# Gate exponential as a power on GpSimd, with score banks, value bias and zero matmuls changed

## The chip, the cores and the metric

The kernel runs on one core of one Trainium2 chip. The metric is the device time of one execution in microseconds (us). A core has five engines that run their own queues in order and meet only at semaphores: TensorE (PE in the profile; its weight loads are PEld), VectorE (DVE), ScalarE (ACT), GpSimd (POOL) and SyncE (SP), which here only issues transfers.

## The reference

A small network of three parts, on x of shape (4, 64, 16, 16), all in float32. Image `b` has 256 positions of 64 channels.

```python
# part 1: attention over the 256 positions of an image, one head
q, k, v = Wq x + bq, Wk x + bk, Wv x + bv
x = gamma * (v @ softmax(q.T k).T) + x
# part 2: layer norm over channels, attention with 4 heads of 16, residual
t = x as tokens (4, 256, 64)
t = t + attention(norm(t))          # weights = softmax(q k / 4), out = weights @ (norm(t) Wv + bv)
# part 3: layer norm, gate over 8 experts, the two best kept, residual
n = norm(t)
probs = softmax(n @ gate_w + gate_b)
cw = probs where among the two largest, else 0
t = t + sum over e of cw[e] * (gelu(n @ W1[e] + b1[e]) @ W2[e] + b2[e])
```

## The kernel before

Everything stays on the chip between the loads at the start and two stores at the end. Each of the four images goes through parts 1 and 2 in steps of its own; part 3 works on two halves of two images each (512 tokens, `hf` 0 and 1).

What each engine does, and in which order, is written out by hand in the table `ORDER` (line 60): for each engine a list of steps with an index, as `cross:4`. Each step is a function that waits for the semaphores it needs, issues its instructions and signals. No scheduler moves anything, so a step that waits holds up all that stands behind it on its engine.

The steps that matter here:

- `heat` (TensorE, line 863): one 128x512 bf16 matmul of a zero tile into `bank_o`, whose result nobody reads. 34 of them stand in the order; six more (`WARM`) run at the very start.
- `cross:n` (TensorE, line 732), n from 0 to 10: for n below 8 the scores of image n // 2 and head pair n % 2 into `s_banks` (four PSUM banks' worth together with `st_banks`); for n of 3 and more also the transposed, shifted scores of index n - 3 into `st_banks`. VectorE's `scores0` and `scores1` (line 494) take row maxima from `s_banks`, TensorE's and VectorE's `shift` bring them into the queries, and ScalarE's `softmax0` and `softmax1` (line 368) take the exponential from `st_banks`.
- `projv` and `v2`: the values of image b. VectorE's `v2_out` (line 487) copies them from PSUM and adds the bias `bv`.
- `mix`, `ocopy`, `attend`, `t2`: the weighted values, their division by the sums, and VectorE's residual add (line 517), which adds `t1`.
- `stat0`, `stat1` (GpSimd, line 277): 1 / sqrt(variance + eps) as a power with exponent -0.5, a 128x2 instruction, after an add.
- `gshift` and `gpick` (VectorE, lines 525 and 535): the gate. `gshift` gives `d`, the logits minus their maximum, 32 numbers a row. ScalarE's `gshift` (line 381) makes `ex`, their exponential. `gpick` ranks the logits by three VectorE instructions (`ahead`, `beaten`, `rank`), then waits for `ex` and makes `cw`.
- `gweights`, `spread`, `cwb`: `cw` transposed (TensorE), masked (ScalarE, `cwm`), split (VectorE, `cwt`), spread over the partitions and copied.
- `up`, `down`, `scale`: the experts; ScalarE's `up` (line 391) is the Gelu. `ysum` (GpSimd) and `ybase`, `ythird`, `yend` (VectorE) add the experts up.

ScalarE keeps one table of functions at a time: Exp is loaded at the start, and a load stands ahead of the first Gelu and wherever Exp and Gelu change. Identity and copies need none.

Of the kernel before, what the change touches and what calls it, by code (L numbers as in the profile page):

```python
# [52 lines left out]
B_END = B_TIE + E * E  # L53
# [8 lines left out]
        heat:0 qk:0 v1:0 logits:0 heat:0 qk:1 v1:1 probs:0 heat:0 heat:0 probs:1 heat:0 values:0 logits:1  # L62
        values:1 heat:0 heat:0 heat:0 heat:0 heat:0 probs:2 xn0:0 heat:0 heat:0 projv:0 proj:0 values:2 cross:0
        xn0:1 heat:0 heat:0 proj:1 cross:1 xn0:2 probs:3 heat:0 heat:0 heat:0 shift:0 cross:2 values:3 heat:0
        cross:3 proj:2 projv:1 heat:0 heat:0 shift:1 cross:4 heat:0 heat:0 heat:0 heat:0 xn0:3 cross:5 projv:2
        proj:3 mix:0 cross:6 heat:0 heat:0 shift:2 attend:0 mix:1 cross:7 heat:0 attend:1 projv:3 cross:8 heat:0
        shift:3 heat:0 heat:0 heat:0 xn1:0 cross:9 heat:0 xn1:1 mix:2 glogits:0 cross:10 up:0 mix:3 attend:2
        gweights:0 up:1 attend:3 spread:0 up:2 heat:0 xn1:2 up:3 spread:1 heat:0 xn1:3 down:0 glogits:1 ystart:0
        up:4 down:1 down:2 gweights:1 up:5 down:3 spread:2 down:4 down:5 up:6 ystart:1 spread:3 up:7 down:6
        down:7""",  # L70
    "scalar": """
        q1:0 expo:0 expo:1 probs:0 q1:1 probs:1 expo:2 xn0:0 probs:2 expo:3 q2:0 k2:0 xn0:1 q2:1 k2:1 xn0:2
        probs:3 softmax0:0 k2:2 q2:2 softmax1:0 xn0:3 softmax0:1 q2:3 k2:3 ocopy:0 softmax1:1 ocopy:1 softmax0:2
        softmax1:2 xn1:0 xn1:1 softmax0:3 ocopy:2 gshift:0 softmax1:3 up:0 ocopy:3 gweights:0 up:1 up:2 up:3
        cwb:0 up:4 cwb:1 xn1:2 up:5 up:6 up:7 xn1:3 cwb:2 cwb:3 gshift:1 up:8 gweights:1 up:9 up:10 up:11 cwb:4
        cwb:5 up:12 up:13 cwb:6 cwb:7 up:14 up:15""",
    "vector": """
        k1:0 v1:0 logits:0 logits:1 k1:1 v1:1 values:0 stat0:0 aggr0:0 logits:2 values:1 xn0:0 stat0:1 logits:3
        aggr0:1 v2:0 xn0:1 values:2 stat0:2 aggr0:2 scores0:0 xn0:2 scores1:0 shift:0 scores0:1 values:3 stat0:3
        aggr0:3 scores1:1 v2:1 shift:1 xn0:3 scores0:2 scores1:2 v2:2 scores0:3 shift:2 attend:0 t2:0 stat1:0  # L80
        aggr1:0 scores1:3 attend:1 v2:3 t2:1 stat1:1 xn1:0 aggr1:1 shift:3 xn1:1 gshift:0 gpick:0 attend:2 t2:2
        stat1:2 gweights:0 aggr1:2 attend:3 t2:3 stat1:3 xn1:2 aggr1:3 xn1:3 scale:0 gshift:1 gpick:1 scale:1
        scale:2 gweights:1 scale:3 ybase:0 scale:4 scale:5 yend:0 ybase:1 scale:6 ythird:1 scale:7 yend:1""",
# [23 lines left out]
def program(nc, xp_d, xt_d, vecs, rowv_d, wqk_d, wv_d, ident_d, w_attn, w1_d, w2_d, sel_d, b2_d, out):  # L107
    with ExitStack() as ctx:
        def sb(name, shape, dt=F32):
            return ctx.enter_context(nc.sbuf_tensor(name, shape, dt))  # L110
# [305 lines left out]
        def _(dve):  # L416
# [70 lines left out]
            def v2_out(b):  # L487
                if fresh(v2_mm, b + 1):
                    dve.wait_ge(v2_mm, b + 1)
                nc.vector.tensor_tensor(v2[:, b, :, :, 0:DH], bank_misc[:, 0:T * C].rearrange("p (t h c) -> p t h c", t=T, h=H),  # L490
                                        rowv[:, B_V2:B_GB].rearrange("p (h c) -> p h c", h=H).unsqueeze(1).to_broadcast([P, T, H, DH]),
                                        ALU.add).then_inc(v2_ready, 1)

# [467 lines left out]
```

## Time and profile before

| | us |
|---|---|
| median of 3 runs (77.55 to 78.11) | 77.74 |
| the profiled execution | 78.09 |
| its span, first to last instruction | 76.3 |

| engine | busy us | share of the span | instructions |
|---|---|---|---|
| TensorE | 69.7 | 91% | 516 |
| TensorE weight loads | 40.9 | 54% | 516 |
| VectorE | 46.7 | 61% | 141 |
| ScalarE | 41.8 | 55% | 74 |
| GpSimd | 17.8 | 23% | 36 |

Times in the trace count from the start of the span. A row of a time line reads: start, duration, engine, line of the kernel, operation, output<-inputs, shapes, count; in brackets how long the engine sat idle before it and what ended that. Matmuls overlap, and their ends are modelled, so a group's busy time is more than the time its instructions add to the queue. In the chain of work that ended last each piece stands with its start, its length, its engine and line. In a table by stretch each engine has its busy time and, in brackets, its instructions that began there, and PEclk is TensorE's granted clock as a share of full speed.

### The profile page before, as it was taken

The page shows a single profiled execution, that of the slowest core. Times are in us where ns is not written, and L with a number is a line of the kernel's source. Part 1 is how long each engine was busy: PE and PEld are TensorE (multiplying, and loading weights), DVE is VectorE, ACT ScalarE, POOL GpSimd, SP SyncE. Part 2 cuts the span into 40 slices and gives each one's busy share as a digit, 9 for nine tenths or more (in the row PEclk, how much of TensorE's full clock was granted, in tenths as well). Part 3 has the DMA queues.
Part 4 walks back from the last instruction along what each step waited for, and adds up shares of the span by engine and source line. Part 5 has one row for each costly group of instructions (what it writes and reads, how often), then busy time and mean ns, then how long its engine had stood idle before and what let it go on. Part 6 is the DMA issues. An engine that isn't in the chain of part 4 may idle for free.

```text
span 76.3 us, 1389 instructions
## 1 busy us (share of the span) xinstructions
PE 69.7 (91%) x516; PEld 40.9 (54%) x516; DVE 46.7 (61%) x141; ACT 41.8 (55%) x74; POOL 17.8 (23%) x36
## 2 busy tenths in 40 slices
PE   3999999999999999899999999999999999999700
PEld 1387887768475675465457556364356444544200
DVE  1004826856965797652779733948535983896980
ACT  1520490466153044756525626999999989539400
POOL 7334240431400040000013310004310049346000
PEclk9999999999999999999999999999999999999995
DMA  0799500000000000000000000000000000001002
GB/s 1 203 279 295 204 13 0 0 0 0 9 0 0 4 0 0 0 9 0 0 0 0 0 0 9 4 0 0 0 0 0 0 0 9 0 0 41 27 0 69
DMA packets 2166, 2.24 MB, mean 29 GB/s; under 512 B 368, under 2 KB 1648, under 8 KB 2160
## 3 DMA queue, kind: packets, MB, share of 16 engines
q1 hardware_dynamic: 1872, 1.96, 8.5%
q10 hardware_dynamic: 288, 0.20, 0.8%
q8 instruction: 4, 0.07, 0.3%
q14 instruction: 2, 0.02, 0.1%
HBM read 1.90 MB, written 0.26 MB: 28 GB/s over the span
## 4 chain that ended last, share of the span: by engine, by line
PE 65%; DVE 18%; POOL 6%; issue 3%; ACT 3%; POOLq 1%; DVEq 0%
PE s_banks L752 11%; PE bank L867 8%; PE bank L772 5%; PE st_banks L754 5%; DVE ye L572 4%; PE bank L684 4%; PE bank L873 4%; POOL ysum L302 4%; DVE nm_pad L502 3%; PE bank L694 3%; PE s_banks L660 3%; PE bank L705 3%; ACT p2t L374 3%; PE bank L716 3%; PE st_banks L673 2%
## 5 line engine op out<-in xcount | busy, mean ns | idle before, releaser
L374 ACT ACTIVATE p2t<-st_banks 128x1024 f32<-128x1024 f32 x8 | 8.2, 1025 | 9.4 <-PE st_banks L754 9.4
L502 DVE TENSOR_REDUCE nm_pad<-s_banks 128x4 f32<-128x1024 f32 x8 | 9.8, 1222 | 5.0 <-PE s_banks L752 5.0
L867 PE MATMUL bank<-warm 128*128 128x512 bf16 x34 | 10.6, 389 | 0.0
L284 POOL TENSOR_SCALAR var_eps<-mv 128x2 f32<-128x2 f32 x8 | 1.8, 223 | 36.1 <-DVE mv L475 36.1
L752 PE MATMUL s_banks<-k,q 32*128 32x256 f32 x64 | 9.1, 398 | 0.4 <-DVE nm_pad L502 0.2
L754 PE MATMUL st_banks<-q2n,k 32*128 32x256 f32 x64 | 9.1, 400 | 0.0
L814 PE MATMUL s_banks<-xs,w 64*128 64x512 f32 x22 | 8.8, 632 | 0.0
L397 ACT ACTIVATE hid<-s_banks,vec 128x512 f32<-128x512 f32 x11 | 7.4, 692 | 2.0 <-PE s_banks L814 1.9
L859 PE MATMUL bank<-hid,w 128*64 128x256 f32 x64 | 8.3, 390 | 0.1
L752 PEld LDWEIGHTS s_banks<-k,q 32*128 32x128 f32 x64 | 5.8, 184 | 2.8 <-issue 1.3
L859 PEld LDWEIGHTS bank<-hid,w 128*64 128x64 f32 x64 | 4.0, 136 | 4.7 <-issue 2.2
L342 ACT ACTIVATE p<-s_banks,nmax 128x256 f32<-128x256 f32 x8 | 3.3, 477 | 5.3 <-DVE nmax L443 5.3
L483 DVE TENSOR_SCALAR xn<-t,mv,rstd 128x128 f32<-128x128 f32 x16 | 4.8, 341 | 2.1 <-POOL rstd L287 2.0
L356 ACT COPY xs<-bank 128x256 f32<-128x256 f32 x8 | 3.0, 374 | 5.2 <-PE bank L694 5.1
L754 PEld LDWEIGHTS st_banks<-q2n,k 32*128 32x128 f32 x64 | 5.6, 184 | 0.5 <-ACT p2t L374 0.2
L287 POOL TENSOR_TENSOR rstd<-var_eps,minus_half 128x2 f32<-128x2 f32 x8 | 5.7, 709 | 0.7
L814 PE MATMUL bank<-xs,w 64*128 64x512 f32 x10 | 5.5, 630 | 0.0
L867 PEld LDWEIGHTS bank<-warm 128*128 128x128 bf16 x34 | 3.2, 102 | 4.1 <-issue 3.0
L572 DVE TENSOR_TENSOR ye<-bank,cwb 128x512 f32<-128x512 f32 x6 | 4.0, 686 | 1.8 <-PE bank L859 1.7
L302 POOL TENSOR_TENSOR ysum<-ye 128x512 f32<-128x512 f32 x2 | 2.7, 1330 | 8.7 <-DVE ye L572 8.7
L772 PE MATMUL bank<-p2t,v 128*32 128x256 f32 x64 | 4.3, 385 | 0.3 <-ACT p2t L374 0.3
L407 ACT COPY cwb<-st_banks 128x512 f32<-128x512 f32 x8 | 4.4, 600 | 0.2 <-DVE ye L575 0.2
(100 smaller groups left out, 124.9 us busy)
## 6 DMA issues: line engine op xcount, KB each, us to landing
w<-in_w SPq DMA_DIRECT2D x2, 256.0 KB, 5.2
xp<-in_xp SPq DMA_DIRECT2D x2, 128.0 KB, 3.0
xt<-in_xt SPq DMA_DIRECT2D x1, 256.0 KB, 3.7
sel<-in_sel SPq DMA_DIRECT2D x1, 256.0 KB, 5.0
out<-res SPq DMA_DIRECT2D x2, 128.0 KB, 1.7
rowv<-in_rowv SPq DMA_DIRECT2D x1, 145.0 KB, 3.8
wqk<-in_wqk ACTq DMA_DIRECT2D x1, 128.0 KB, 2.9
wa<-in_w_attn SPq DMA_DIRECT2D x1, 100.0 KB, 4.7
```

Of the source, the lines that this page charges most:

```text
L287: nc.gpsimd.tensor_tensor(rstd[:, ln, b, :], var_eps[:, ln, b, :], minus_half[:], ALU.pow).then_inc(rstd_ready[ln], 1)
L302: nc.gpsimd.tensor_tensor(ysum[:, hf, 0], ye[:, hf, 0], ye[:, hf, 1], ALU.add).then_inc(ysum_ready, 1)
L374: nc.scalar.activation(p2t[:, hp, b % PRING], st_banks[:], ACT.Exp, scale=DH ** -0.5).then_inc(p2t_ready[hp], 1)
L397: nc.scalar.activation(hid[:, k % HRING, :], z_bank(k), ACT.Gelu, bias=col(V_B1 + k % E)).then_inc(hid_ready, 1)
L502: nc.vector.tensor_reduce(nm, s_banks[:], AX_X, ALU.max, negate=True).then_inc(nmax2_ready[hp], 1)
L572: nc.vector.tensor_tensor(ye[:, hf, e], y_bank(i), gates, ALU.mult).then_inc(ye_ready, 1)
L752: last_s = nc.tensor.matmul(s_banks[:, h, t, :], q2[head(hp, h), b, rows(t)], k2[head(hp, h), b, :], start=True, stop=True, tile_position= ...
L754: last_st = nc.tensor.matmul(st_banks[:, h, t, :], k2[head(shp, h), sb_, rows(t)], q2n[head(shp, h), sb_, :], start=True, stop=True, tile_ ...
L772: last = nc.tensor.matmul(bank_o[hd * 32:(hd + 1) * 32, 0:N], v2[:, b, j, hd, :], p2t[:, hd // 2, b % PRING, hd % 2, j, :], start=(j == 0) ...
L814: nc.tensor.matmul(z_bank(k), w1[side(s), e * HID:(e + 1) * HID], xs[side(s), 1, 2 * hf:2 * hf + 2, :].rearrange("p b n -> p (b n)"), star ...
L859: last = nc.tensor.matmul(y_bank(i)[side(b), r, :], w2[:, 2 * e + r, :], hid[:, (2 * i + r) % HRING, b * N:(b + 1) * N], start=True, stop= ...
L867: nc.tensor.matmul(bank_o[:], warm[:, 0:P], warm[:], start=True, stop=True)
```

## The change

Four things are edited, and all four lists of `ORDER` are written anew.

1. The gate's exponential. ScalarE's step `gshift` is gone. GpSimd has a step `gexp`, which computes `ex` as the constant e, from a row of 32 copies of it in `rowv`, to the power `d`: a 128x32 `tensor_tensor` with `pow`.
2. Score banks. The transposed scores of index 6 (image 3, first head pair) go to `s_banks` instead of `st_banks`.
3. Value bias. ScalarE copies the values out of PSUM without bias, in the step `v2`. GpSimd has a step `bias` that makes `t1b` = `t1` + `bv` for each image, and the residual adds `t1b`. The attention weights of a row add up to one, so this gives the same sum.
4. Zero matmuls. All 34 `heat` steps are gone from the order; the six at the start stay.

The diff, without the lists of `ORDER` for TensorE and VectorE:

```diff
+IN_SCORES = (6,)
 ...
-B_END = B_TIE + E * E
+B_E = B_TIE + E * E
+B_END = B_E + TH * E
 ...
     "scalar": """
+        q1:0 expo:0 expo:1 probs:0 q1:1 probs:1 expo:2 probs:2 xn0:0 expo:3 v2:0 q2:0 k2:0 xn0:1 v2:1 probs:3
+        q2:1 k2:1 xn0:2 q2:2 softmax0:0 xn0:3 k2:2 softmax1:0 k2:3 v2:2 q2:3 softmax0:1 ocopy:0 softmax1:1
+        softmax0:2 ocopy:1 v2:3 softmax1:2 xn1:0 ocopy:2 softmax0:3 xn1:1 softmax1:3 up:0 ocopy:3 up:1
+        up:2 gweights:0 up:3 up:4 up:5 xn1:2 cwb:0 up:6 up:7 cwb:1 xn1:3 cwb:2 cwb:3 up:8 up:9 up:10
+        gweights:1 up:11 cwb:4 cwb:5 up:12 up:13 cwb:6 cwb:7 up:14 up:15""",
 ...
     "gpsimd": """
-        fill:0 gamma:0 selround:0 b2split:0 stat0:0 stat0:1 stat0:2 stat0:3 stat1:0 stat1:1 stat1:2 stat1:3
-        ysum:0 ysum:1""",
+        fill:0 gamma:0 b2split:0 selround:0 bias:0 stat0:0 bias:1 stat0:1 bias:2 stat0:2 stat0:3 bias:3 stat1:0
+        stat1:1 gexp:0 stat1:2 stat1:3 gexp:1 ysum:0 ysum:1""",
 ...
+        def soft_banks(b, hp):
+            return s_banks if HP * b + hp in IN_SCORES else st_banks
 ...
+            def bias(b):
+
+                if b == 0 and fresh(in_rowv, 16):
+                    pool.wait_ge(in_rowv, 16)
+                if fresh(t1_ready, 2 * b + 2):
+                    pool.wait_ge(t1_ready, 2 * b + 2)
+                nc.gpsimd.tensor_tensor(t1b[:, b], t1[:, b], rowv[:, B_V2:B_GB].unsqueeze(1).to_broadcast([P, T, C]), ALU.add).then_inc(t1b_ready, 1)
+
+            def gexp(hf):
+
+                if fresh(gate_shifted, hf + 1):
+                    pool.wait_ge(gate_shifted, hf + 1)
+                nc.gpsimd.tensor_tensor(ex[:, hf], rowv[:, B_E:B_END].rearrange("p (t e) -> p t e", t=TH), d[:, hf], ALU.pow).then_inc(gate_exp, 1)
 ...
+            def v2_out(b):
+                if fresh(v2_mm, b + 1):
+                    act.wait_ge(v2_mm, b + 1)
+                nc.scalar.copy(v2[:, b, :, :, 0:DH], bank_misc[:, 0:T * C].rearrange("p (t h c) -> p t h c", t=T, h=H)).then_inc(v2_ready, 1)
 ...
-                nc.scalar.activation(p2t[:, hp, b % PRING], st_banks[:], ACT.Exp, scale=DH ** -0.5).then_inc(p2t_ready[hp], 1)
+                nc.scalar.activation(p2t[:, hp, b % PRING], soft_banks(b, hp)[:], ACT.Exp, scale=DH ** -0.5).then_inc(p2t_ready[hp], 1)
 ...
-            def gshift(hf):
-                if fresh(gate_shifted, hf + 1):
-                    act.wait_ge(gate_shifted, hf + 1)
-                nc.scalar.activation(ex[:, hf], d[:, hf], ACT.Exp).then_inc(gate_exp, 1)
 ...
-                nc.vector.tensor_tensor(t2_of(b), o2n[:, b], t1[:, b], ALU.add).then_inc(t2_ready, 1)
+                if fresh(t1b_ready, b + 1):
+                    dve.wait_ge(t1b_ready, b + 1)
+                nc.vector.tensor_tensor(t2_of(b), o2n[:, b], t1b[:, b], ALU.add).then_inc(t2_ready, 1)
 ...
-                    take("st0", p2t_ready[shp], sb_ + 1)
-                    take("st1", p2t_ready[shp], sb_ + 1)
+                    name = "s" if n - LAG in IN_SCORES else "st"
+                    take(f"{name}0", p2t_ready[shp], sb_ + 1)
+                    take(f"{name}1", p2t_ready[shp], sb_ + 1)
 ...
+    rowv[:, B_E:B_END] = np.exp(1.0)
```

Three places in the instruction order. First ScalarE between the two halves of part 3, before: the last copies of half 0 (`xs`, `cwb`), the gate's exponential `ex` of half 1 with its table loads, and the first Gelu (`hid`) of half 1.

```order
L397 ACTIVATE hid<-s_banks,vec 128x512 x2
L356 COPY xs<-bank 128x256
L407 COPY cwb<-st_banks 128x512 x2
L384 ACT_TABLE_LOAD
L384 ACTIVATE ex<-d 128x32
L397 ACT_TABLE_LOAD
L397 ACTIVATE hid<-bank,vec 128x512
L389 ACTIVATE cwm<-bank,vec 128x256
```

The same place of the changed kernel:

```order
L413 ACTIVATE hid<-s_banks,vec 128x512 x2
L423 COPY cwb<-st_banks 128x512
L372 COPY xs<-bank 128x256
L423 COPY cwb<-st_banks 128x512 x2
L413 ACTIVATE hid<-bank,vec 128x512
L413 ACTIVATE hid<-s_banks,vec 128x512 x2
L405 ACTIVATE cwm<-bank,vec 128x256
```

The two loads and `ex` are gone, and three Gelu steps instead of one stand ahead of the mask `cwm`.

Second GpSimd in part 3, the changed kernel; `ex` is the new power, the pairs of L286 and L289 are `stat1:1`, `stat1:2` and `stat1:3`, and `ysum` starts the expert sums. Before, the two L303 rows were not there.

```order
L289 TENSOR_TENSOR rstd<-var_eps,minus_half 128x2
L303 TENSOR_TENSOR ex<-rowv,d 128x32
L286 TENSOR_SCALAR var_eps<-mv 128x2
L289 TENSOR_TENSOR rstd<-var_eps,minus_half 128x2
L286 TENSOR_SCALAR var_eps<-mv 128x2
L289 TENSOR_TENSOR rstd<-var_eps,minus_half 128x2
L303 TENSOR_TENSOR ex<-rowv,d 128x32
L318 TENSOR_TENSOR ysum<-ye 128x512
```

The power of half 0 stands ahead of `stat1:2`, that of half 1 ahead of the first expert sum.

Third TensorE at the end of part 2, before: `cross:9` and `cross:10` (L754), the transposes of `xn1:1` (L694), `mix:2` and `mix:3` (L772), the gate's logits (L791) and the first `up` (L814).

```order
L754 MATMUL st_banks<-q2n,k 128x256 x4
L867 MATMUL bank<-warm 128x512
L694 MATMUL bank<-ident,xn 128x128 x2
L772 MATMUL bank<-p2t,v 32x256 x8
L791 MATMUL s_banks<-wa,xs 128x8 x4
L754 MATMUL st_banks<-q2n,k 128x256 x4
L814 MATMUL s_banks<-xs,w 128x512 x2
L772 MATMUL bank<-p2t,v 32x256 x8
```

The same stretch of the changed kernel; L793 is `attend:2`.

```order
L784 MATMUL bank<-p2t,v 32x256 x8
L766 MATMUL s_banks<-q2n,k 128x256 x4
L766 MATMUL st_banks<-q2n,k 128x256 x4
L793 MATMUL bank<-ident,o 128x128 x2
L705 MATMUL bank<-ident,xn 128x128 x2
L803 MATMUL s_banks<-wa,xs 128x8 x4
L826 MATMUL s_banks<-xs,w 128x512 x2
L784 MATMUL bank<-p2t,v 32x256 x8
```

`cross:9` and `cross:10` stand next to each other, in two different bank pairs, and the zero matmul is gone.

## Rows read from the trace of the kernel before

**Rows 1.** The page: span, and busy us of each engine with its share.
```profile
span 76.3 us, 1389 instructions
PE 69.7 (91%) x516; PEld 40.9 (54%) x516; DVE 46.7 (61%) x141; ACT 41.8 (55%) x74; POOL 17.8 (23%) x36
```

**Rows 2.** Busy time by stretch: start:end, length, engines, granted clock, DMA share, GB/s.
```profile
18.50:49.00 30.50, 29.81 (x267) 17.81 (x266) 20.67 (x58) 14.16 (x24) 3.71 (x8) 1.00 0.01 2
49.00:72.00 23.00, 22.61 (x156) 11.09 (x154) 15.86 (x51) 19.66 (x34) 7.33 (x9) 1.00 0.02 6
```

**Rows 3.** The chain that ended last, in order of time: start, length, engine, line.
```profile
4.34 0.85 PE bank L636 x2
...
8.25 0.43 PE bank L636 x2
...
14.06 1.08 PE bank L867 x5
...
18.55 1.07 PE s_banks L752 x8
...
38.83 0.41 PE s_banks L752
...
43.61 1.06 PE st_banks L754 x8
...
46.90 1.08 PE st_banks L754 x8
...
49.18 1.07 PE bank L772 x16
```

**Rows 4.** Instructions grouped by line and shape: busy us, mean ns, idle before.
```profile
L867 PE MATMUL bank<-warm 128*128 128x512 bf16 x34 | 10.6, 389 | 0.0
L502 DVE TENSOR_REDUCE nm_pad<-s_banks 128x4 f32<-128x1024 f32 x8 | 9.8, 1222 | 5.0 <-PE s_banks L752 5.0
...
L287 POOL TENSOR_TENSOR rstd<-var_eps,minus_half 128x2 f32<-128x2 f32 x8 | 5.7, 709 | 0.7
...
L379 ACT COPY o<-bank 128x256 f32<-128x256 f32 x4 | 1.5, 371 | 1.4 <-PE bank L772 1.4
...
L308 POOL TENSOR_TENSOR ysum<-ysum,ye 128x512 f32<-128x512 f32 x1 | 1.3, 1272 | 0.1
...
L296 POOL TENSOR_TENSOR b_lo<-b,b_hi 128x128 fp32r<-128x128 f32 x1 | 0.5, 454 | 0.1
```

**Rows 5.** Time line: an exponential of part 1, and the gate of half 0.
```profile
13.96 0.84 ACT L342 ACTIVATE p<-s_banks,nmax 128x256 f32<-128x256 f32 x2 [2.37 <-DVE nmax L443]
...
47.39 0.19 DVE L533 TENSOR_TENSOR d<-lg,g 128x32 f32<-128x32 f32 x1
...
48.87 0.19 DVE L547 TENSOR_REDUCE g<-ex 128x4 f32<-128x32 f32 x1
...
51.81 0.41 DVE L561 TENSOR_TENSOR cwt<-bank,cwm 128x256 fp32r<-128x256 f32 x1
```

**Rows 6.** Time line of ScalarE between the halves of part 3.
```profile
58.47 1.28 ACT L384 ACT_TABLE_LOAD   x1
...
61.45 0.69 ACT L397 ACTIVATE hid<-bank,vec 128x512 f32<-128x512 f32 x1
```

**Rows 7.** Time line: GpSimd and VectorE side by side at two places, and the end.
```profile
52.77 0.71 POOL L287 TENSOR_TENSOR rstd<-var_eps,minus_half 128x2 f32<-128x2 f32 x1
...
53.18 0.29 DVE L520 TENSOR_TENSOR t<-o2n,t 128x128 f32<-128x128 f32 x1
...
67.73 1.39 POOL L302 TENSOR_TENSOR ysum<-ye 128x512 f32<-128x512 f32 x1 [2.26 <-DVE ye L572]
...
68.02 1.39 DVE L605 TENSOR_TENSOR res<-base,ye 128x256 f32<-128x256 f32 x1
...
73.72 0.43 DVE L605 TENSOR_TENSOR res<-base,ye 128x256 f32<-128x256 f32 x1
```

**Rows 8.** Busy time of the zero matmuls alone (L867), from 58 to 72 us.
```profile
58.00:72.00 14.00, 0.00 (x0) 0.00 (x0) 1.00 0.03 11
```

More of the change, by code:

```diff
@@ L61 @@
     "tensor": """
[L62 to L70, printed above, removed]
-    "scalar": """
[L72 to L76, printed above, removed]
@@ L77 @@
-    "vector": """
[L78 to L83, printed above, removed]
+        qk:0 v1:0 logits:0 qk:1 v1:1 probs:0 probs:1 values:0 logits:1 values:1 probs:2 xn0:0 projv:0 proj:0
@@ new lines @@
+        values:2 cross:0 xn0:1 probs:3 projv:1 cross:1 proj:1 values:3 cross:2 xn0:2 shift:0 proj:2 cross:3
+        xn0:3 shift:1 cross:4 projv:2 proj:3 cross:5 mix:0 shift:2 cross:6 attend:0 projv:3 cross:7 mix:1
+        cross:8 attend:1 shift:3 xn1:0 mix:2 cross:9 cross:10 attend:2 xn1:1 glogits:0 up:0 mix:3 up:1 attend:3
+        gweights:0 up:2 xn1:2 spread:0 up:3 down:0 xn1:3 ystart:0 spread:1 glogits:1 down:1 up:4 down:2 down:3
+        up:5 gweights:1 down:4 spread:2 up:6 down:5 spread:3 up:7 down:6 ystart:1 down:7""",
@@ new lines @@
+    "vector": """
+        k1:0 v1:0 logits:0 logits:1 k1:1 v1:1 values:0 stat0:0 aggr0:0 logits:2 values:1 xn0:0 logits:3 stat0:1
+        aggr0:1 xn0:1 values:2 scores0:0 stat0:2 aggr0:2 scores1:0 xn0:2 values:3 stat0:3 aggr0:3 scores0:1
+        shift:0 xn0:3 scores1:1 shift:1 scores0:2 scores1:2 shift:2 scores0:3 attend:0 t2:0 stat1:0 aggr1:0
+        scores1:3 xn1:0 attend:1 shift:3 t2:1 stat1:1 aggr1:1 xn1:1 attend:2 t2:2 stat1:2 aggr1:2 gshift:0
+        gpick:0 xn1:2 attend:3 gweights:0 t2:3 stat1:3 aggr1:3 xn1:3 scale:0 gshift:1 scale:1 gpick:1 scale:2
+        scale:3 gweights:1 ybase:0 scale:4 scale:5 yend:0 scale:6 ybase:1 ythird:1 scale:7 yend:1""",
@@ L139, in program @@
         p1t = sb("p1t", [P, PRING, T, N])
-        t1 = sb("t1", [P, NB, T, C])
+        t1, t1b = sb("t1", [P, NB, T, C]), sb("t1b", [P, NB, T, C])
         stats = sb("stats", [P, 2, NB, T, 6])
@@ L311, in ysum_add @@
                 nc.gpsimd.tensor_tensor(yfold[:, hf], ysum[:, hf, 1 - hf, 0], ysum[:, hf, 1 - hf, 1], ALU.add).then_inc(yfolded, 1)
-            steps = dict(gamma=gamma, fill=fill, selround=selround, ysum=ysum_add, b2split=b2split, stat0=lambda b: stat(0, b), stat1=lambda b: stat(1, b))
+            steps = dict(gamma=gamma, fill=fill, selround=selround, ysum=ysum_add, gexp=gexp, bias=bias, b2split=b2split, stat0=lambda b: stat(0, b), stat1=lambda b: stat(1, b))
             for kind, which in order["gpsimd"]:
@@ L407, in cwb_out @@
                 nc.scalar.copy(cwb[:, q % CRING, r], st_banks[:, r]).then_inc(cwb_ready, 1)
-            steps = dict(q1=q1_out, expo=expo, probs=probs, xn0=lambda b: xn_t(0, b), xn1=lambda b: xn_t(1, b), q2=q2_out, k2=k2_out,
+            steps = dict(q1=q1_out, expo=expo, probs=probs, xn0=lambda b: xn_t(0, b), xn1=lambda b: xn_t(1, b), q2=q2_out, k2=k2_out, v2=v2_out,
                          softmax0=lambda b: softmax(b, 0), softmax1=lambda b: softmax(b, 1), ocopy=ocopy,
-                         gshift=gshift, gweights=gweights, up=up, cwb=cwb_out)
+                         gweights=gweights, up=up, cwb=cwb_out)
             for kind, which in order["scalar"]:
@@ L485, in xn_t @@
                 ins.then_inc(xn_ready[ln], 1)
[L487 to L492, printed above, removed]
             def scores(b, hp):
@@ L611, in _ @@
                          aggr0=lambda b: aggr(0, b), aggr1=lambda b: aggr(1, b), xn0=lambda b: xn_t(0, b), xn1=lambda b: xn_t(1, b),
-                         v2=v2_out, scores0=lambda b: scores(b, 0), scores1=lambda b: scores(b, 1),
+                         scores0=lambda b: scores(b, 0), scores1=lambda b: scores(b, 1),
                          shift=shift, attend=attend, t2=residual,
@@ L753, in cross @@
                         if soft:
-                            last_st = nc.tensor.matmul(st_banks[:, h, t, :], k2[head(shp, h), sb_, rows(t)], q2n[head(shp, h), sb_, :], start=True, stop=True, tile_position=((2 * shp + h) * HR, 0))
+                            last_st = nc.tensor.matmul(soft_banks(sb_, shp)[:, h, t, :], k2[head(shp, h), sb_, rows(t)], q2n[head(shp, h), sb_, :], start=True, stop=True, tile_position=((2 * shp + h) * HR, 0))
                 if score:
@@ L938 @@
     first = np.arange(E)[None, :] < np.arange(E)[:, None]
-    rowv[:, B_TIE:B_END] = np.where(first, f32(0), np.finfo(f32).tiny).astype(f32).reshape(E * E)
+    rowv[:, B_TIE:B_E] = np.where(first, f32(0), np.finfo(f32).tiny).astype(f32).reshape(E * E)
+    rowv[:, B_E:B_END] = np.exp(1.0)
     ident = np.eye(P, dtype=f32)
```

4 lines of the change are left out of this document (2 added, 2 removed).

## The prediction

> **What bounds the kernel now.** I read the page's busy shares first, then busy time by stretch, then the chain that ended last, then time lines of the places that the diff touches. TensorE is busy for 91% of the span, every other engine for 61% or less [rows 1]. That looks like a TensorE bound, but 34 of its matmuls are zero matmuls (the step `heat`) that compute nothing: 10.6 us of busy time at a mean of 389 ns, overlaps counted [rows 4]. So the stretches have to be read apart. From 18.5 to 49 us ScalarE is busy for 14.16 of 30.5 us; there a ring of TensorE (a `cross` step, 1.07 us [rows 3]) and VectorE (the row maxima, 1222 ns [rows 4]) goes round, since the next scores need the bank that the maxima read. From 49 to 72 us ScalarE is busy for 19.66 of 23 us [rows 2]: there the gate, the Gelu steps and their table loads set the pace, and VectorE's gate arithmetic and closing sums end the kernel at 73.72 + 0.43 = 74.15 us [rows 7].
>
> **The change part by part.** I walked the new order by hand: each step starts when its engine is free and its last input is there, with the durations of before and about 0.05 us per hand-over. Five check points carry the sum.
>
> *Zero matmuls.* In most places a real wait stands behind them, so removing them gives less than their 10.6 us; nothing is the lower bound. At the start one slot goes at the low clock, 0.43 us (a fifth of 1.08 us [rows 3], doubled). The run of five ends at 15.14 us, while the exponential that the next step needs ends at 13.96 + 0.84 = 14.80 us [rows 5], so 0.34 us is free there. Of these 0.77 us I carry 0.65: `cross:0` starts at 17.9 instead of 18.55 us [rows 3].
>
> *New order in the attention.* Before, `cross:0` to `cross:7` takes 38.83 - 18.55 = 20.28 us [rows 3], 2.90 a step. The ring alone needs 1.07 + 1.22 + 0.15 for two hand-overs = 2.44. In the new order the projections and `mix:0` no longer stand between one `cross` and the next where that costs; I get starts at 17.9, 20.4, 23.2, 26.5, 29.25, 31.7, 34.45 and 36.9. The steps over 2.5 are those where `values:3`, statistics or `xn0:3` stand ahead of the maxima on VectorE. So `cross:7` comes 1.9 us earlier.
>
> *Score bank and value bias.* `cross:9` writes `s_banks`, free by then, so `cross:10` no longer waits for `softmax0:3`: before they start at 43.61 and 46.90 [rows 3], in the walk at 42.4 and 43.5. Most of that is spent again, since ScalarE's queue puts `xn1:1` and its wait between the two exponentials; `mix:3` starts at 46.9 instead of 49.18 [rows 3], 2.3 us earlier. The four value copies move to ScalarE, at most the 371 ns of a copy of twice the width [rows 4] each: hidden in ScalarE's 16 idle microseconds there [rows 2]. Without that cover it would be 1.5 us. The four bias adds on GpSimd (454 ns each by the add of the same shape [rows 4]) are due only at the residual, more than ten microseconds later; they are free unless they sit in front of a `stat` step, where one costs up to 0.45 us. The transfer of `rowv` grows by 32 of 290 columns, and VectorE's first value step waits for it: under a tenth of a microsecond, inside the allowance below.
>
> *Table loads.* Before, ScalarE goes from Gelu to Exp and back for 32 numbers per row: the first load starts at 58.47, the next Gelu at 61.45 [rows 6], 2.98 us. In the first half the tiny exponential comes before Gelu's table and costs no load. So 2.98 us of ScalarE leave the second half.
>
> *The price of the power, the unknown.* No row shows a 128x32 power. The nearest is `rstd`'s, 128x2, 709 ns [rows 4]. An add on GpSimd takes 454 ns for 128 columns and 1272 for 512 [rows 4], 2.13 ns a column on 0.18 us; so the power's 709 holds 0.53 us that an add would not. If that is entry cost, 32 columns take 0.709 + 30 x 0.0021 = 0.77 us. If it is paid per column (0.264), they take 0.18 + 32 x 0.264 = 8.6 us. Nothing excludes either end. The row measured is sixteen times narrower, so I take the geometric middle, 2.6 us, an estimate. What covers it: from `d` at 47.39 to the sum that reads `ex` at 48.87 [rows 5] lies 1.48 us, less `d`'s own 0.19 = 1.3 us. Behind the waiting sum stand VectorE's `cw`, then TensorE's `gweights`, then ScalarE's `cwm` and all later Gelu steps, because every queue is in order; GpSimd's `stat1:2` waits behind the power too. In the first half the walk has `d` done at 47.0, `ex` at 49.65, `cwt` at 51.85, against 51.81 before [rows 5]: the 2.3 us are spent on the power. With 0.77 us `cwt` would start at 50.65. In the second half `scale:1` stands between `d` and the ranking, so 2.4 us are covered and the wait is 0.35 us.
>
> *The rest.* From `cwt:0` to the end took 74.15 - 51.81 = 22.3 us. The walk gives 20.5: of the 2.98 us of loads 1.2 are lost again, because GpSimd's sums (1.39 us [rows 7]) and VectorE's closing sums come to set the end. The end is at 72.35 us, 1.8 earlier.
>
> Sum: the profiled execution took 78.09 us for a span of 76.3 [rows 1]. 78.09 - 1.8 = 76.3; I add 0.5, my choice, for hand-overs that a walk misses: 76.8. That execution lies 0.35 us above the median of 77.74, so the median should come to **76.4 us**.
>
> **A rule against the rows.** The two loads and the small exponential between them took 2.98 us [rows 6]. The Trainium skill ("ScalarE: Activation LUTs", What ACT_TABLE_LOAD costs) gives some 2.66 us for a switch with its drain, so 5.3 for two; by that figure the sum would come out 2.3 us lower. The rows hold both switches and the exponential in 2.98 us, so the sum stays with them.
>
> **Rivals.**
>
> *The power is paid by the column.* The narrow row has 0.53 us for only two columns, which speaks for it; the narrow power's steady 709 ns says nothing either way. Each microsecond over 2.6 costs about one in each half: at 8.6 us 76.4 + 2 x 6 = 88.4. It decides from 1.3 / 2 over my value, about 3.3 us, upward. This rival ends slower.
>
> *GpSimd's power holds VectorE up.* VectorE's last sum of the first half took 1.39 us beside a GpSimd add from 67.73 to 69.12, its twin 0.43 alone [rows 7]; both inputs lie in SBUF, as do those of the ranking. Against it: the residual add, also with two SBUF inputs, ran from 53.18 in 0.29 us, inside a power that lasted from 52.77 to 53.48 [rows 7]. If the wide power blocks, the ranking runs behind it instead of beside it: 1.25 us in each half, 78.9. The Trainium skill ("SBUF — State Buffer", Who interferes with whom) says that a VectorE instruction with two SBUF inputs and a GpSimd instruction that reads SBUF block one another for the whole instruction; the row at 68.02 agrees with that, the one at 53.18 does not.
>
> *The clock falls without the zero matmuls.* The granted clock reads 1.00 in both stretches [rows 2]. Durations tell more: the first projection pair took 0.85 us, the same pair later 0.43 [rows 3], that is 1.2 GHz at the start and 2.4 after the first zero matmuls and projections. From 58 to 72 us no zero matmul runs and the record still reads 1.00 [rows 8], which speaks against a fall, weakly. If the level were low for half of the eight `cross` steps with maxima, 4 x 1.07 = 4.3 us: 80.7.
>
> *Nothing is gained.* The waits that zero matmuls hid are real and the new order meets them again: 77.7.
>
> **How the numbers follow.** Forecast 0.42; power by the column 0.30; VectorE held up 0.10; clock 0.11; nothing gained 0.07. The forecast's own range is 74.6 (power at 0.77 us, 1.6 less, and 0.2 for the added allowance) to 77.5. The range for all is 74.6 to 88.5: the long power lies inside it, and what lies outside is a fall of the clock on top of it. One per cent is about what a measurement can tell from no change here. Faster by over 1% (below 77.0): 0.38 of the forecast and 0.04 of others, 0.42. Slower (above 78.5): 0.27 of the long power, 0.04, 0.09, 0.40. The rest, 0.18, is the same.
>
> **What would show it.** The GpSimd row of `ex`, 128x32, has the price: 2.6 us, or near 0.8, or near 8.6. The wait of VectorE's gate sum for it should be over 1 us in the first half and under 0.5 in the second. ScalarE should show two table loads in all, and no idle at the second Gelu run. `cross:0` should start near 17.9, `cross:7` near 36.9, the eighth exponential right behind the seventh but for `xn1:1`. The ranking's rows at 0.42 us would clear the port, longer ones would not; doubled matmul rows after 8 us would show the clock. A power row over 3.3 us makes the forecast wrong.

## The result and the profile after

| | before | changed kernel |
|---|---|---|
| median, us | 77.92 (77.55 to 78.13) | 91.04 (87.97 to 95.30) |
| profiled execution, us | 78.09 | 88.47 |
| its span, us | 76.3 | 86.7 |

The change makes the kernel slower: the ratio is 1.133, with an interval of 1.123 to 1.143. The four executions took 88.0, 88.5, 93.6 and 95.3 us; the ratio, the profile and what follows are those of the two shorter ones, as every ratio and every price below leaves out executions more than 1.5% above the shortest of their kernel. Experiments 2, 3 and 6 to 9 come back to the 5 to 7 us that the others took more.

The page of the changed kernel: span, busy us of each engine, the granted clock in 40 slices, and the costliest group of instructions.

```profile
span 86.7 us, 1328 instructions
PE 67.0 (77%) x482; PEld 37.7 (43%) x482; DVE 47.0 (54%) x137; ACT 40.0 (46%) x74; POOL 30.3 (35%) x42
...
PEclk9999999999999999999999998556999975569995
...
L303 POOL TENSOR_TENSOR ex<-rowv,d 128x32 f32<-128x32 f32 x2 | 10.9, 5474 | 8.8 <-DVE d L544 8.8
```

The clock in 40 slices before:

```profile
PEclk9999999999999999999999999999999999999995
```

Against [rows 1] TensorE has fallen from 91% of the span to 77%, GpSimd has 12.5 us more, and the clock, which stood at full speed up to its last slice before, has two dips ahead of that slice. The power takes 5.47 us. Who waits for it stands in the waits of the changed kernel (us in total, times, longest):

```profile
ACT cwm L405 <- PE bank L812: 8.0, 2, 4.2
DVE g L558 <- POOL ex L303: 7.8, 2, 4.5
...
PE bank L812 <- DVE ye L586: 4.3, 1, 4.3
```

In half 0 that is the chain which the prediction named: the gate's sum `g`, then `cw`, then the transposes of the gate's weights on TensorE (L812), then the mask `cwm` on ScalarE. In half 1 the prediction left out one link. The transposes write a bank that an expert's product has to free first, and this product (L586) stands in VectorE's queue behind `g` and `cw`: `cw` is done at 70.57 us, the product at 71.84, and only then TensorE goes on.

```profile
71.89 0.69 PE L812 MATMUL bank<-ident,cw 128*128 128x128 f32 x2 [4.25 <-DVE ye L586]
```

The time lines of GpSimd, VectorE and TensorE in half 0 of the changed kernel:

```profile
47.46 5.53 POOL L303 TENSOR_TENSOR ex<-rowv,d 128x32 f32<-128x32 f32 x1 [3.12 <-DVE d L544]
```

```profile
47.75 0.42 DVE L552 TENSOR_TENSOR beaten<-ahead,rowv 128x256 f32<-128x256 f32 x1
48.21 0.42 DVE L554 TENSOR_REDUCE rank<-beaten 128x32 f32<-128x256 f32 x1
53.09 0.19 DVE L558 TENSOR_REDUCE g<-ex 128x4 f32<-128x32 f32 x1 [4.46 <-POOL ex L303]
...
55.27 0.42 DVE L572 TENSOR_TENSOR cwt<-bank,cwm 128x256 fp32r<-128x256 f32 x1 [0.21 <-ACT cwm L405]
```

```profile
47.08 1.13 PE L826 MATMUL s_banks<-xs,w 64*128 64x512 f32 x4 [0.38 <-DVE lg L539]
48.14 1.07 PE L784 MATMUL bank<-p2t,v 128*32 128x256 f32 x16
49.14 0.69 PE L826 MATMUL bank<-xs,w 64*128 64x512 f32 x1
...
54.04 0.69 PE L812 MATMUL bank<-ident,cw 128*128 128x128 f32 x2 [3.40 <-DVE cw L564]
54.66 1.22 PE L826 MATMUL s_banks<-xs,w 64*128 64x512 f32 x1
```

The ranking is done at 48.63 us, `ex` comes at 52.99, so `cwt` starts at 55.27 for 51.81 [rows 5]. TensorE stands still for 3.40 us, and the same expert matmul (L826) takes 0.69 us ahead of the wait and 1.22 behind it. Busy time by stretch of the changed kernel (columns as in [rows 2]; the granted clock is the third number from the end):

```profile
48.00:50.50 2.50, 2.50 (x24) 0.92 (x22) 0.59 (x2) 2.02 (x5) 2.50 (x1) 1.00 0.00 0
50.50:54.00 3.50, 0.14 (x2) 0.00 (x0) 0.82 (x5) 0.49 (x1) 3.40 (x3) 0.91 0.02 5
54.00:60.00 6.00, 5.96 (x18) 2.29 (x20) 2.84 (x12) 3.24 (x7) 0.93 (x2) 0.50 0.00 0
60.00:62.00 2.00, 2.00 (x16) 1.18 (x16) 0.40 (x1) 1.84 (x4) 0.00 (x0) 0.94 0.00 0
...
67.50:72.00 4.50, 0.25 (x3) 0.11 (x2) 2.85 (x8) 0.69 (x1) 3.22 (x3) 0.83 0.00 0
72.00:76.00 4.00, 4.00 (x18) 1.87 (x18) 1.22 (x3) 1.74 (x4) 1.31 (x2) 0.50 0.00 0
```

After each stretch in which TensorE waits, the clock is at 0.50, the lower of its two levels: for about 6 us after the first and 4 after the second, and TensorE is busy for 5.96 and 4.00 us of them. The Trainium skill ("TensorE: Matmul & The Clock Gate", HAM oscillation — how this bites in real kernels) describes this for waits on transfers, bursts of matmuls that each start at half speed; this trace shows it for a wait on GpSimd, 1.22 us for 0.69.

### The profile page after: what moved, and what is told of

Its sections match the earlier page's. It is cut to its first block, busy times and chain, and to the rows that moved or that the text cites. A ratio compares the mean times of both kernels' runs of the same rounds, so it can differ in the third digit from the quotient of the medians.

```text
span 86.7 us, 1328 instructions
## 1 busy us (share of the span) xinstructions
PE 67.0 (77%) x482; PEld 37.7 (43%) x482; DVE 47.0 (54%) x137; ACT 40.0 (46%) x74; POOL 30.3 (35%) x42
## 4 chain that ended last, share of the span: by engine, by line
PE 51%; DVE 21%; POOL 14%; ACT 5%; issue 5%; DVEq 0%; ACTq 0%
POOL ex L303 13%; PE s_banks L764 10%; PE s_banks L826 6%; PE bank L871 5%; DVE nm_pad L511 4%; PE bank L695 4%; PE bank L885 3%; PE st_banks L684 3%; PE bank L705 2%; ACT p2t L395 2%; PE st_banks L841 2%; PE st_banks L766 2%; PE bank L647 2%; DVE res L616 2%; PE bank L716 2%
## 5 line engine op out<-in xcount | busy, mean ns | idle before, releaser
L303 POOL TENSOR_TENSOR ex<-rowv,d 128x32 f32<-128x32 f32 x2 | 10.9, 5474 | 8.8 <-DVE d L544 8.8
L826 PE MATMUL s_banks<-xs,w 64*128 64x512 f32 x22 | 11.4, 831 | 0.4 <-DVE lg L539 0.4
L286 POOL TENSOR_SCALAR var_eps<-mv 128x2 f32<-128x2 f32 x8 | 1.8, 222 | 24.6 <-DVE mv L491 24.6
L395 ACT ACTIVATE p2t<-st_banks 128x1024 f32<-128x1024 f32 x7 | 7.2, 1024 | 6.3 <-PE st_banks L766 6.3
L871 PE MATMUL bank<-hid,w 128*64 128x256 f32 x64 | 9.8, 436 | 0.0
L766 PE MATMUL st_banks<-q2n,k 32*128 32x256 f32 x56 | 8.0, 400 | 0.2 <-ACT p2t L395 0.2
L812 PE MATMUL bank<-ident,cw 128*128 128x128 f32 x4 | 1.4, 448 | 7.7 <-DVE ye L586 4.3
L826 PE MATMUL bank<-xs,w 64*128 64x512 f32 x10 | 6.5, 730 | 0.0
L289 POOL TENSOR_TENSOR rstd<-var_eps,minus_half 128x2 f32<-128x2 f32 x8 | 5.7, 716 | 0.7
L766 PEld LDWEIGHTS st_banks<-q2n,k 32*128 32x128 f32 x56 | 4.9, 184 | 0.7 <-ACT p2t L395 0.6
L405 ACT ACTIVATE cwm<-bank,vec 128x256 fp32r<-128x256 f32 x2 | 0.9, 474 | 8.0 <-PE bank L812 8.0
```

The lines of the kernel that those rows point to most:

```text
L289: nc.gpsimd.tensor_tensor(rstd[:, ln, b, :], var_eps[:, ln, b, :], minus_half[:], ALU.pow).then_inc(rstd_ready[ln], 1)
L303: nc.gpsimd.tensor_tensor(ex[:, hf], rowv[:, B_E:B_END].rearrange("p (t e) -> p t e", t=TH), d[:, hf], ALU.pow).then_inc(gate_exp, 1)
L395: nc.scalar.activation(p2t[:, hp, b % PRING], soft_banks(b, hp)[:], ACT.Exp, scale=DH ** -0.5).then_inc(p2t_ready[hp], 1)
L766: last_st = nc.tensor.matmul(soft_banks(sb_, shp)[:, h, t, :], k2[head(shp, h), sb_, rows(t)], q2n[head(shp, h), sb_, :], start=True, stop ...
L826: nc.tensor.matmul(z_bank(k), w1[side(s), e * HID:(e + 1) * HID], xs[side(s), 1, 2 * hf:2 * hf + 2, :].rearrange("p b n -> p (b n)"), star ...
L871: last = nc.tensor.matmul(y_bank(i)[side(b), r, :], w2[:, 2 * e + r, :], hid[:, (2 * i + r) % HRING, b * N:(b + 1) * N], start=True, stop= ...
```

## Experiments

**The theory** after the first look: the power is the cause, once by its waits and once by the clock that falls in them. **Its rivals:** the missing zero matmuls or the new order are the cause (B); the low clock costs little (C).

**1. The price by width.** Seven powers at the end of GpSimd's queue of the changed kernel:

```diff
+            for i, n in enumerate((2, 4, 8, 16, 32, 64, 128)):
+                nc.gpsimd.tensor_tensor(pw[:, i, 0:n], pa[:, 0:n], pb[:, 0:n], ALU.pow)
```

> The changed kernel with seven powers of constants at the end of GpSimd's queue, 128 partitions by 2, 4, 8, 16, 32, 64 and 128 numbers. Theory A, paid by the column behind an entry: 0.39 + 0.159 us a column, so 0.71, 1.0, 1.7, 2.9, 5.5, 10.6 and 20.7 us. Rival: by blocks or with a size from which it gets cheaper, so that 2 to 16 columns take about the same, or 64 and 128 hardly more than 32.

Its groups by shape on GpSimd (busy us, mean ns):

```profile
L338 POOL TENSOR_TENSOR pw<-pa,pb 128x128 f32<-128x128 f32 x1 | 20.8, 20774 | 0.0
...
L338 POOL TENSOR_TENSOR pw<-pa,pb 128x32 f32<-128x32 f32 x1 | 5.4, 5421 | 0.0
L338 POOL TENSOR_TENSOR pw<-pa,pb 128x16 f32<-128x16 f32 x1 | 2.9, 2894 | 0.0
...
L338 POOL TENSOR_TENSOR pw<-pa,pb 128x4 f32<-128x4 f32 x1 | 1.0, 1010 | 0.0
...
L338 POOL TENSOR_TENSOR pw<-pa,pb 128x2 f32<-128x2 f32 x1 | 0.7, 709 | 0.0
```

Nearly a straight line: (20.774 - 0.709) / 126 = 0.159 us a column on an entry of 0.39 us. The widths not shown are 10.54 us for 64 columns, on the line, and 1.79 for 8, which is 0.12 above it. (The execution took 138.3 us, with 43 us of added powers.)

**2. The exponential back on ScalarE**, all else as in the changed kernel.

```diff
-        stat1:1 gexp:0 stat1:2 stat1:3 gexp:1 ysum:0 ysum:1""",
+        stat1:1 stat1:2 stat1:3 ysum:0 ysum:1""",
+        ... softmax1:3 gshift:0 up:0 ... cwb:3 gshift:1 up:8 ...
+            def gshift(hf):
+                nc.scalar.activation(ex[:, hf], d[:, hf], ACT.Exp).then_inc(gate_exp, 1)
```

> The changed kernel with the gate's exponential back on ScalarE (half 0 ahead of the first Gelu, half 1 between the halves with its two table loads); score banks, value bias and the order without zero matmuls stay. Theory A, the wide power is the loss: the attention's gain of 1.0 us (mix:3 at 48.14 for 49.18) is kept, cwt of half 0 comes at about 50.8, the clock reads 1.00 throughout, and the time is 76 to 77.5 us. Rival B, the loss lies in the missing zero matmuls and the new order: over 80 us, with matmul rows at the low clock after 50 us.

**3. A multiply for the power.**

```diff
-                nc.gpsimd.tensor_tensor(ex[:, hf], ..., d[:, hf], ALU.pow).then_inc(gate_exp, 1)
+                nc.gpsimd.tensor_tensor(ex[:, hf], ..., d[:, hf], ALU.mult).then_inc(gate_exp, 1)
```

> The changed kernel with a multiply in place of the power, on the same engine, with the same operands and at the same place in the queue: it leaves out the exponential, so the gate's weights are not the reference's. Theory A: the instruction takes about 0.3 us for 5.5, VectorE's waits of 4.5 and 3.3 us go, so does the fall of the clock (no stretch under 0.95 after 8 us), and the time is 74 to 76 us, some 13 us under the changed kernel, though the two powers hold only 10.9. Rival B, missing zero matmuls or the new order: 80 us or more. Rival C, the waits cost only themselves and the clock nothing: about 88 - 7.8 = 80.

Both gave two answers. The exponential on ScalarE took 77.57 us once and 87.4, 87.7 and 87.8 in three executions (median 87.53); the multiply 77.20 once and 87.7 to 89.8 in three (median 88.78). The single short executions speak for the theory, though 77.20 us lies above the 74 to 76 expected of the multiply; the others fit B: something beside the power costs 10 us, in some executions. The traces are of long ones. First the exponential on ScalarE, by stretch, then the changed kernel, whose program is the same up to 46 us:

```profile
13.50:16.50 3.00, 1.78 (x11) 1.06 (x11) 2.61 (x11) 2.12 (x6) 1.29 (x4) 0.94 0.00 0
16.50:34.00 17.50, 17.04 (x68) 11.84 (x70) 7.54 (x23) 3.86 (x11) 3.54 (x8) 0.50 0.00 1
```

```profile
13.50:16.50 3.00, 1.77 (x13) 1.06 (x12) 2.54 (x11) 2.19 (x6) 1.30 (x3) 1.00 0.00 0
16.50:34.00 17.50, 15.58 (x146) 10.48 (x145) 11.34 (x28) 8.53 (x19) 3.48 (x8) 1.00 0.01 1
```

TensorE is busy for 1.8 of 3 us in both, and then the clock falls to 0.50 for some 20 us in one and not in the other. The time line of TensorE in the changed kernel shows the idle pieces ahead of that point:

```profile
14.24 0.80 PE L684 MATMUL st_banks<-ident,p 128*128 128x128 f32 x4 [0.42 <-ACT p L358]
15.29 0.41 PE L705 MATMUL bank<-ident,xn 128*128 128x128 f32 x2 [0.25 <-DVE xn L499]
16.25 0.51 PE L727 MATMUL bank<-wa,xs 64*128 64x64 f32 x3 [0.55 <-ACT xs L372]
```

The kernel before had five zero matmuls where the first of these pieces lies and two where the third lies, none at the second.

**4. Zero matmuls in the waits for the power**, 14 and 17 of them, in the changed kernel.

```diff
-        gweights:0 up:2 xn1:2 spread:0 ...
-        up:5 gweights:1 down:4 ...
+        heat:0 (14 times) gweights:0 up:2 xn1:2 spread:0 ...
+        up:5 heatst:0 (17 times) gweights:1 down:4 ...
```

`heatst` is the same zero matmul with its output in `st_banks`.

> The changed kernel with 14 zero matmuls (128x512) just ahead of the transposes of the gate's weights of half 0 and 17 ahead of those of half 1, so that TensorE works while it waits for the power. Theory A, the clock that falls in these waits is a part of the loss: granted clock near 1.00 from 50 to 62 and from 70 to 78 us, the matmul rows of the experts at 0.69 for 1.2 and the spreads' at 1.08 for 1.97, the two waits of VectorE as long as before, and about 83 us, 5 less than the changed kernel. Rival C, the low clock costs little since VectorE and ScalarE set the pace behind the wait: over 87 us.

The median is 86.89 us; the three executions with a mean granted clock of 0.99 took 83.0, 83.2 and 83.6 us (ratio to the kernel before 1.070, 1.060 to 1.080). The profile is of one in which the clock fell at 18 us, and came back at 36; these stretches, and the wait, lie behind that:

```profile
54.00:60.00 6.00, 6.00 (x40) 2.26 (x36) 1.43 (x6) 3.00 (x5) 5.92 (x3) 1.00 0.01 3
...
72.00:78.00 6.00, 5.53 (x33) 2.60 (x33) 3.65 (x10) 1.60 (x3) 4.16 (x4) 1.00 0.01 3
```

```profile
DVE g L558 <- POOL ex L303: 7.7, 2, 4.5
```

VectorE waits as long as before, the clock stays at 1.00, and 88.2 - 83.2 = 5.0 us are back. The changed kernel had some 10 us at half speed behind its waits, which by this clock alone would lose 5 us, an estimate that agrees. C falls: about half of what the power costs, it costs through the clock.

**5. The power alone**, moved to GpSimd in the kernel before, with its 34 zero matmuls.

```diff
-        ocopy:2 gshift:0 softmax1:3 ... cwb:3 gshift:1 up:8 ...
+        ocopy:2 softmax1:3 ... cwb:3 up:8 ...
-        stat1:0 stat1:1 stat1:2 stat1:3
+        stat1:0 stat1:1 gexp:0 stat1:2 stat1:3 gexp:1
```

> The kernel before with only the gate's exponential moved to GpSimd as the power; its 34 zero matmuls, banks, value bias and order otherwise stay. Theory A2 (the power and what its waits do to the clock cost about 10 us by themselves): the power takes 5.5 us, VectorE waits 4 to 4.5 us for it in half 0 and about 3 in half 1, the clock falls behind both waits, and every execution is at 85 to 88 us. Rival F, the zero matmuls of the old order that stand between the halves keep the clock up, and only the waits themselves are paid, less the 3 us of table loads: 80 to 83 us.

89.44 us, ratio 1.155 (1.146 to 1.164), above the 85 to 88 expected: the power alone does all of it and 1 us more. The wait and a stretch behind it:

```profile
DVE g L556 <- POOL ex L296: 8.9, 2, 4.5
```

```profile
54.00:60.00 6.00, 5.24 (x20) 2.19 (x23) 3.65 (x19) 3.82 (x7) 1.24 (x4) 0.72 0.00 0
```

The zero matmuls of the old order don't help there: in half 0 they stand behind the transposes that wait in TensorE's queue, and in half 1 the order has none near them. F falls.

**6. The kernel before without its 34 zero matmuls**, nothing else changed.

```diff
-        heat:0 qk:0 v1:0 logits:0 heat:0 qk:1 ...
+        qk:0 v1:0 logits:0 qk:1 ...
```

> The kernel before without its 34 zero matmuls and with nothing else changed. A2: two kinds of executions, one at 77 to 78.5 us and one 8 to 11 us longer in which the granted clock falls at about 16 us and stays at 0.50 for 15 to 25 us. Rival E, the old order has enough work between 13 and 17 us, and it is the new order that makes the gaps: all executions at 77 to 78.5 us.

92.23 us (89.4 to 95.0), ratio 1.149 (1.141 to 1.157): not two kinds, as expected, but only long ones. So the new order is not needed for the loss, and E falls. By stretch, then the same of the kernel before:

```profile
13.50:16.50 3.00, 1.88 (x12) 1.16 (x10) 2.38 (x11) 1.67 (x5) 0.99 (x4) 0.91 0.00 0
16.50:34.00 17.50, 17.04 (x78) 11.54 (x77) 7.91 (x23) 3.79 (x10) 1.73 (x4) 0.50 0.01 1
34.00:49.00 15.00, 13.28 (x96) 7.79 (x88) 6.17 (x9) 6.41 (x10) 0.83 (x2) 0.58 0.00 1
```

```profile
13.50:16.50 3.00, 2.88 (x19) 1.79 (x19) 2.59 (x11) 1.46 (x4) 1.06 (x3) 1.00 0.00 0
```

**7, 8 and 9. Five zero matmuls between 13 and 17 us**, in the changed kernel, in that of experiment 2, and in that of experiment 3.

```diff
-        ... logits:1 values:1 probs:2 xn0:0 projv:0 proj:0
+        ... logits:1 values:1 heat:0 heat:0 probs:2 heat:0 xn0:0 heat:0 heat:0 projv:0 proj:0
```

> The changed kernel with five of the 34 zero matmuls put back, all between 13 and 17 us: two ahead of probs:2, one ahead of xn0:0, two ahead of projv:0, where TensorE sat idle for 0.42, 0.25 and 0.55 us. Theory A2, two causes: the power and its waits cost about 10 us in every execution, and beside that the clock falls at about 16 us in some executions, behind these three idle pieces, for another 6 to 7. By A2 every execution is at 87.5 to 88.5 us, none near 94, and the clock reads 1.00 from 16 to 50 us. Rival D, the fall has its cause in the whole stretch (the missing work up to 40 us) or in the chip and not in these gaps: some executions at 93 to 95 us as without them.

> The changed kernel with the exponential back on ScalarE and the same five zero matmuls between 13 and 17 us. A2: every execution at 76.5 to 78 us, the clock at 1.00 from 8 us to the end, mix:3 at about 48.1. Rival D: some executions at 87 to 88 us as without them.

> The changed kernel with a multiply in place of the power (so the exponential is left out) and the same five zero matmuls. It is what the change would be with an exponential that costs next to nothing. A2: every execution within 75 to 77.5 us, so that the two powers account for 11 to 13 us of the changed kernel's 88. Where the clock still falls in the shorter wait for the gate's weights (from 58 to 61 us in the run without the five), the time is at the upper end. Rival D: some executions at 87 to 90 us.

| | without the five, us | with the five, us: median (range) |
|---|---|---|
| power | 88.0 to 95.3 | 87.4 (86.4 to 88.5) |
| exponential on ScalarE | 77.6 to 87.8 | 77.24 (76.95 to 78.7, 10 executions) |
| multiply | 77.2 to 89.8 | 76.8 (76.4 to 78.9) |

No execution of the three is near the long ones any more: D falls. One at 78.7 and one at 78.9 us lie above what was expected, and two with the power, at 86.4 and 86.9, below. These ran on another chip than experiments 2 and 3; on that same chip the kernel of experiment 6 was long in all four executions, so the chip alone does not keep the clock up. The stretch of the version on ScalarE that answers to those above:

```profile
13.50:16.50 3.00, 2.79 (x17) 1.36 (x17) 2.36 (x10) 2.40 (x6) 1.29 (x4) 1.00 0.00 0
16.50:34.00 17.50, 15.58 (x144) 10.25 (x142) 11.57 (x28) 8.54 (x19) 3.32 (x7) 1.00 0.01 1
```

So in the new order five zero matmuls carry the clock through the first half; five in the old order were not tried. By means, the power costs 86.64 - 76.66 = 10.0 us against a multiply in its place and 86.64 - 77.23 = 9.4 against ScalarE's exponential. And the two table loads that the change is rid of, with the exponential between them, cost 77.23 - 76.66 = 0.57, about 0.6 us, against that multiply.

**10. Half of the power**, with the five: a power on 16 columns, a multiply on the other 16.

```diff
+                for part, op in ((slice(2, 4), ALU.mult), (slice(0, 2), ALU.pow)):
+                    last = nc.gpsimd.tensor_tensor(ex[:, hf, part], ..., d[:, hf, part], op)
+                ...
```

> The changed kernel with the five early zero matmuls and a gate exponential of half the width: a power on 16 of the 32 columns and a multiply on the other 16 (so half of the exponential is left out). The instruction pair takes 2.9 + 0.2 = 3.1 us, near the 2.6 that the prediction took. If the prediction's sum was right but for the price of the power, VectorE waits about 1.9 us in half 0 and 0.9 in half 1, and the time is 76.8 (the multiply alone) + 2.5 = 79 us, or 76.9 by the prediction's own slope. If the clock falls already behind so short a wait, 81 to 83 us. By a straight line in the power's length between 76.8 and 87.4 us it would be 82.4.

79.74 us (79.3 to 80.7), near the 79 of a sum that is wrong in the power's price alone. VectorE's wait in half 0, TensorE's waits in both halves, and the stretches behind them:

```profile
50.23 0.19 DVE L560 TENSOR_REDUCE g<-ex 128x4 f32<-128x32 f32 x1 [2.40 <-POOL ex L304]
```

```profile
51.19 0.44 PE L814 MATMUL bank<-ident,cw 128*128 128x128 f32 x2 [1.34 <-DVE cw L566]
...
64.31 0.44 PE L814 MATMUL bank<-ident,cw 128*128 128x128 f32 x2 [1.90 <-DVE ye L588]
```

```profile
54.00:60.00 6.00, 6.00 (x47) 3.23 (x46) 3.33 (x10) 4.15 (x9) 2.41 (x3) 1.00 0.00 0
...
66.00:72.00 6.00, 6.00 (x33) 2.56 (x34) 3.73 (x6) 4.16 (x8) 1.45 (x2) 0.76 0.01 3
```

The price is not straight in the power's length. The pair takes 3.47 and 3.07 us where the multiply took 0.36 and 0.24: some 3.0 us more in each half cost 79.59 - 76.66 = 2.9 us. The next 2.2 us, up to the whole power, cost 86.64 - 79.59 = 7.0. Behind the first wait, 1.34 us of TensorE, the clock has not fallen; behind the second, 1.90 us, it has briefly.

**11. The ranking of half 1 ahead of the second expert's product**, in the version on ScalarE with the five.

```diff
-        ... scale:0 gshift:1 scale:1 gpick:1 scale:2
+        ... scale:0 gshift:1 gpick:1 scale:1 scale:2
```

> The version with the exponential on ScalarE and five zero matmuls, and on VectorE the ranking of half 1 ahead of the second expert's product instead of behind it. In the run without this edit one ranking instruction took 1.38 us beside GpSimd's first expert sum, 0.42 in half 0; with it the ranking is over before that sum starts. If that lies on the path, 76.3 to 76.9 us for 77.24. Rival: TensorE's next expert waits for the bank that the second product frees, and the time is 77.2 or more.

77.65 us, ratio 0.996 (0.991 to 1.000) against 0.992 without this edit: no gain. On VectorE `beaten` is down to 0.42 us as meant, but TensorE waits for the bank that the second product frees, as the rival had it; that this wait takes up the gain is not shown by a run of its own:

```profile
62.05 1.08 PE L876 MATMUL bank<-hid,w 128*64 128x256 f32 x8 [0.74 <-DVE ye L588]
```

Five of the twelve executions took 78.7 to 79.1 us. The profile is of one of them, and its clock falls between 46 and 50 us, beside the gate of half 0:

```profile
48.00:50.00 2.00, 2.00 (x16) 0.59 (x16) 1.86 (x9) 1.58 (x2) 0.00 (x0) 0.50 0.00 0
```

**12. Three more zero matmuls at 44 to 46 us**, in the version on ScalarE with the five.

```diff
-        cross:9 cross:10 attend:2 xn1:1 glogits:0 up:0
+        cross:9 cross:10 attend:2 heat:0 xn1:1 heat:0 heat:0 glogits:0 up:0
```

> The version with the exponential on ScalarE and five zero matmuls, and three more: one ahead of xn1:1 and two ahead of glogits:0, at 44 to 46 us, where TensorE sat idle for 0.37 and 0.55 us. In two earlier versions the clock fell briefly at about 50 us in some executions (0.84 in the stretch from 49 to 54 us) and these took 78.7 us for 77.2. A2: those executions are gone, all lie at 76.9 to 77.6 us, about 0.8% under the kernel before. Rival: the three stand in the way, or the fall has another cause; some executions at 78.7 or all above 77.6 us.

77.35 us (76.98 to 77.81 in twelve executions), ratio 0.994 (0.990 to 0.998). None is at 78.7, but five lie above the 77.6 expected. The same stretch:

```profile
48.00:50.00 2.00, 2.00 (x20) 0.86 (x15) 1.70 (x8) 1.99 (x4) 0.00 (x0) 1.00 0.00 0
```

With the 0.992 (0.989 to 0.995) of the version with five, these two come out ahead of both kernels, by less than 1%: the score banks, the value bias, the new order, five or eight zero matmuls for 34, and the exponential left on ScalarE.

## Why the prediction was wrong

The forecast was 76.4 us; the two shorter executions took 88.2, and the median of all four, 91.04, lies above the range as well. The step that failed is "The price of the power, the unknown": the term of 2.6 us, a geometric middle, is 5.47. The bounds of 0.77 and 8.6 us held it. The mechanism that decided is the first rival, a price by the column, with 0.159 us a column on a large entry where the rival had 0.264 on a small one. By the prediction's own slope of one microsecond in each half, 5.47 gives 76.4 + 2 x 2.87 = 82.1. The waits themselves followed the sum: VectorE waited 4.46 us in half 0 and 3.29 in half 1.

A second step failed with it. The sum priced a wait as its length, "Each microsecond over 2.6 costs about one in each half", where a longer one also halves the speed of what comes behind. By experiment 4 that is 88.2 - 83.2 = 5.0 us, a term that the sum lacked; experiment 10 shows both regimes.

The 1.1 us left between 82.1 and 83.2 are near the 1.2 us that the attention gained less than the walk said (`mix:3` at 48.14 for 46.9), but that they meet is partly luck. With the power at 0.77 us the prediction's sum gives 74.8, and with a multiply in its place experiment 9 measured 76.7 by the mean: the rest of the sum was some 1.9 us too low. It is luck too that the rival's 88.4 us meets 88.2, since it had a power of 8.6 us and no fall of the clock.

*Zero matmuls.* `cross:0` starts at 18.34 us, forecast 17.9, before 18.55: the walk did not count the idle pieces of 0.42, 0.25 and 0.55 us. Its larger miss is the term of nothing for the clock. The reason given, a record at 1.00 from 58 to 72 us without any of them [rows 8], was true of another stretch, in which real matmuls fill TensorE [rows 2]. In the rival "The clock falls without the zero matmuls" the mechanism was right and the size too small: 4.3 us, where their removal alone cost 12 us in the two shorter executions of experiment 6 and 17 in the others. In the changed kernel it cost 5 to 7 us, by experiment 7, and only in the two longer executions.

*New order in the attention.* `cross:0` to `cross:7` takes 19.32 us (18.34 to 37.66), forecast 19.0, before 20.28: three quarters of the gain are there.

*Score bank and value bias.* `cross:9` and `cross:10` run together at 43.22 us as meant, but `mix:3` starts at 48.14, forecast 46.9: it stands behind the first `up` in TensorE's queue, which begins at 47.08. From `cross:7` on that is 10.48 us for 10.35 before, so this edit gained nothing at `mix:3`. The value bias was not tested apart.

*Table loads.* They are gone, two in all as forecast; but they lay beside VectorE's ranking and cost about 0.6 us. The prediction had left 1.8 of their 2.98 us as a gain.

*GpSimd's power holds VectorE up.* Wrong: `beaten` took 0.42 us inside the power. *Nothing is gained* is nearest to what the other three edits do: with five zero matmuls and the exponential on ScalarE they give 0.8%.

## What to carry to other kernels

Before moving an elementwise function to another engine, time that function there at the width that it will have: a row of 2 columns leaves the price of 32 open by a factor of ten, and what stood to be won here was about 0.6 us. Price a new wait of TensorE twice, by its length and by the low clock behind it, and read TensorE's idle pieces in the new order before taking zero matmuls away: here five in the right places kept the clock up through the first half.
